# Row dot products moved from TensorE to VectorE, the final addition read from PSUM, and a new order of the graphs' steps on every engine

### What does this kernel compute?

```python
x = x + gat(relu(layernorm(x)), W, a, adj)     # x [64, 256, 512], adj [64, 256, 256]
x = x + mha(relu(layernorm(x)), adj, Wq, bq, Wk, bk, Wv, bv, Wo, bo)

def gat(h, W, a, adj):                         # W [512, 512], a [1024, 1]
    Wh = h @ W
    s_i, s_j = Wh @ a[:512, 0], Wh @ a[512:, 0]
    e = leaky(s_i[:, :, None] + s_j[:, None, :])            # leaky: slope 0.2
    e = where(adj > 0, e, -9e15)
    return leaky(softmax(e, axis=1) @ Wh)

def mha(h, adj, ...):                          # 8 heads of 64
    q, k, v = h @ Wq + bq, h @ Wk + bk, h @ Wv + bv
    logits = where(adj > 0, q @ k.T / sqrt(64), -1e9)       # of each head
    return relu((softmax(logits) @ v) @ Wo + bo)
```

### What was edited?

- Step S leaves TensorE, with the vectors W a that it needed and the work that made them at the beginning. The row terms are now made on VectorE: for each of the two row blocks of a graph, two multiplications of the 128x512 product WH in PSUM with a row of `a`, summed along the row (`row_dots`).
- The final step on VectorE (`y_linear`, `y_result`) writes its intermediate back to the PSUM bank of WO and reads it from there, and frees the bank only then. `mixed` is gone: ScalarE writes to `x1`, and GpSimd adds the input in place.
- `ot` has two buffers. The lags change: WH from 2 to 1, PV from 5 to 4; `PASSES_BEHIND` goes from 6 to 5; the ring has one place less per pass.
- The order of the steps within a pass is new on all five engines. Shown is TensorE's; the queue of the DMAs, GpSimd, ScalarE and VectorE are reordered as thoroughly. The transpose of the second layer's h (`transpose_h1`) is now the last of its pass in the DMA queue, of graph i - 2.

```diff
-PJ_ORDER = (("PV0", 5), ("PV1", 5), ("ZT", 2), ("WH0", 2), ("V0", 4), ("WH1", 2), ("V1", 4), ("Q0", 3), ("K0", 3),
-            ("AT0", 2), ("WO0", 5), ("WO1", 5), ("AT1", 2), ("Q1", 3), ("K1", 3), ("OB", 3), ("S", 1))
-PASSES_BEHIND = 6
+PJ_ORDER = (("V0", 4), ("ZT", 2), ("V1", 4), ("Q0", 3), ("K0", 3), ("Q1", 3), ("WO0", 5), ("WO1", 5), ("AT0", 2),
+            ("AT1", 2), ("K1", 3), ("OB", 3), ("WH0", 1), ("WH1", 1), ("PV0", 4), ("PV1", 4))
+PASSES_BEHIND = 5
...
-        wa = sb("wa", [P, KC, 2], F32)
...
+        a_rows = sb("a_rows", [P, 2, D], F32)
...
-        mixed = sb("mixed", [P, RT, D], F32)
...
-        ot = sb("ot", [P, 2, RT, KC, P], F16)
+        ot = [sb(f"ot{i}", [P, 2, RT, KC, P], F16) for i in range(2)]
...
+        dot_terms = z_neg[:].bitcast(F16)
...
             def transpose_o(g):
                 sp.wait_ge(o_lo_done, g + 1)
-                need_product(sp, "WO0", g - 1)
-                need_product(sp, "WO1", g - 1)
-                sp.dma_start_transpose(ot[:].rearrange("p t r c q -> p (t r c) q"),
-                                       o_parts[:].rearrange("p t n -> p (t n)")).then_inc(ot_landed, 16)
+                need_product(sp, "WO0", g - 2)
+                need_product(sp, "WO1", g - 2)
+                sp.dma_start_transpose(ot[g % 2][:].rearrange("p t r c q -> p (t r c) q"),
+                                       o_parts[:].rearrange("p t n -> p (t n)")).then_inc(ot_landed[g % 2], 16)
 
...
...
             def residual(g, r):
                 need_evicted(pool, f"AT{r}", g)
-                need(pool, y_done, 2 * (g - 2))
-                pool.tensor_tensor(x1[g % 3][:, r, :], mixed[:, r, :], x_in[g % 2][:, r, :], ALU.add).then_inc(x1_done, 1)
+                pool.tensor_tensor(x1[g % 3][:, r, :], x1[g % 3][:, r, :], x_in[g % 2][:, r, :], ALU.add).then_inc(x1_done, 1)
...
-            def attention_terms(g):
-                pe.wait_ge(h0t_landed[g % 2], 16 * (g // 2 + 1))
-                if g == 0:
-                    pe.wait_ge(wa_lo_done, 1)
-                dst, t = take_pj("S", g), h0t[g % 2]
-                for r in range(RT):
-                    both, heads = dst[:, 4 * r:4 * r + 4], dst[:, 4 * r:4 * r + 2]
-                    pe.matmul(both, t[:, 0, r, 0, :], wa_parts[:, 0, :, :], start=True, stop=False)
-                    for c in range(KC):
-                        pe.matmul(heads, t[:, 1, r, c, :], wa_hi[:, c, :], start=False, stop=False)
-                    for c in range(1, KC):
-                        last = pe.matmul(both, t[:, 0, r, c, :], wa_parts[:, c, :, :], start=False, stop=(c == KC - 1))
-                last.then_inc(pj_ready, 1)
-
...
-                need_evicted(pe, "S", g)
+                pe.wait_ge(s_done, 4 * (g + 1))
...
             def body(i):
-                if live(i - 5):
-                    probs_times_v(i - 5, 0)
-                    probs_times_v(i - 5, 1)
+                if live(i - 4):
+                    scores(i - 4, 1)
+                    project_v(i - 4, 0)
                 if live(i - 2):
                     spread_terms(i - 2)
-                if live(i - 4):
-                    scores(i - 4, 1)
-                if live(i - 2):
-                    project_wh(i - 2, 0)
-                if live(i - 4):
-                    project_v(i - 4, 0)
-                if live(i - 2):
-                    project_wh(i - 2, 1)
                 if live(i - 4):
                     project_v(i - 4, 1)
                 if live(i - 3):
                     project_qk(i - 3, "q", 0)
                     project_qk(i - 3, "k", 0)
-                if live(i - 2):
-                    mix_rows(i - 2, 0)
+                    project_qk(i - 3, "q", 1)
+                    scores(i - 3, 0)
                 if live(i - 5):
                     project_o(i - 5, 0)
-                if live(i - 3):
-                    scores(i - 3, 0)
-                if live(i - 5):
                     project_o(i - 5, 1)
                 if live(i - 2):
+                    mix_rows(i - 2, 0)
                     mix_rows(i - 2, 1)
                 if live(i - 3):
-                    project_qk(i - 3, "q", 1)
                     project_qk(i - 3, "k", 1)
                 if i == 3:
                     sum_out_bias()
                 if live(i - 1):
-                    attention_terms(i - 1)
+                    project_wh(i - 1, 0)
+                    project_wh(i - 1, 1)
+                if live(i - 4):
+                    probs_times_v(i - 4, 0)
+                    probs_times_v(i - 4, 1)
...
             def mix_leaky(g, r):
                 mixed_rows = product(f"AT{r}", g)
-                need(act, x1_done, 2 * (g - 1) + r + 1)
-                act.activation(mixed[:, r, :], mixed_rows, ACT.Prelu, scale=1 / WS ** 2,
+                if g >= 3:
+                    need_evicted(act, "WO1", g - 3)
+                act.activation(x1[g % 3][:, r, :], mixed_rows, ACT.Prelu, scale=1 / WS ** 2,
...
-            def s_sums(g):
-                need_product(dve, "S", g)
-                need_product(dve, "ZT", g - 1)
-                need(dve, z_leaky_done, g)
-                dve.tensor_reduce(s_terms[:], pj[:, bank("S", g), 0:4 * RT].rearrange("p (r part s) -> p r s part", part=2, s=2),
-                                  AX_X, ALU.add).then_inc(pj_free[bank("S", g)], 1)
+            def row_dots(g, r):
+
+                dve.wait_ge(wh_hi_done, 2 * g + r + 1)
+                if g == 0:
+                    dve.wait_ge(a_loaded, 16)
+                if r == 0:
+                    need(dve, z_leaky_done, g)
+                    need(dve, z_exp_done, g)
+                for s in range(2):
+                    need(dve, s_done, 4 * g + 2 * r + s - 1)
+                    dve.scalar_tensor_tensor(out=dot_terms[:, s, :], in0=pj[:, bank(f"WH{r}", g), :], scalar=1.0,
+                                             in1=a_rows[:, s, :], op0=ALU.mult, op1=ALU.mult,
+                                             accum_out=s_terms[:, r, s:s + 1]).then_inc(s_done, 1)
 
...
             def y_linear(g, r):
                 need_product(dve, f"WO{r}", g)
+                if g == 0:
+                    need_evicted(dve, "OB", 0)
+                rows = pj[:, bank(f"WO{r}", g), :]
+                dve.scalar_tensor_tensor(out=rows, in0=rows, scalar=1 / WS ** 2, in1=out_bias[:], op0=ALU.mult,
+                                         op1=ALU.add).then_inc(y_linear_done, 1)
+
+            def y_result(g, r):
+                dve.wait_ge(y_linear_done, 2 * g + r + 1)
                 need(dve, y_stored, 16 * g)
-                dve.scalar_tensor_tensor(out=y_out[:, r, :], in0=pj[:, bank(f"WO{r}", g), :], scalar=1 / WS ** 2, in1=out_bias[:],
-                                         op0=ALU.mult, op1=ALU.add).then_inc(pj_free[bank(f"WO{r}", g)], 1)
-
-            def y_result(g, r):
-                need_evicted(dve, f"WO{r}", g)
-                dve.scalar_tensor_tensor(out=y_out[:, r, :], in0=y_out[:, r, :], scalar=0.0, in1=x1[g % 3][:, r, :],
-                                         op0=ALU.max, op1=ALU.add).then_inc(y_done, 1)
+                dve.scalar_tensor_tensor(out=y_out[:, r, :], in0=pj[:, bank(f"WO{r}", g), :], scalar=0.0, in1=x1[g % 3][:, r, :],
+                                         op0=ALU.max, op1=ALU.add).then_inc(pj_free[bank(f"WO{r}", g)], 1)
 
...
-            def attention_vectors():
-                dve.wait_ge(w_loaded["gat"], 16)
-                dve.wait_ge(a_loaded, 16)
-                for c in range(KC):
-                    for s in range(2):
-                        if c:
-                            dve.wait_ge(wa_summed, 2 * (c - 1) + s + 1)
-                        dve.scalar_tensor_tensor(out=wa_prod[:, s, :], in0=w_raw["gat"][:, c, :], scalar=WS, in1=a_rows[:, s, :],
-                                                 op0=ALU.mult, op1=ALU.mult, accum_out=wa[:, c, s:s + 1]).then_inc(wa_summed, 1)
```

More of the change, by code:

```diff
@@ L194, in build @@
         o_lo_done = sem("o_lo_done")
-        ot_landed = sem("ot_landed")
-        y_done = sem("y_done")
+        ot_landed = [sem(f"ot_landed{i}") for i in range(2)]
+        y_linear_done = sem("y_linear_done")
         y_stored = sem("y_stored")
@@ L266, in transpose_o @@
                 sp.wait_ge(o_lo_done, g + 1)
-                need_product(sp, "WO0", g - 1)
-                need_product(sp, "WO1", g - 1)
-                sp.dma_start_transpose(ot[:].rearrange("p t r c q -> p (t r c) q"),
-                                       o_parts[:].rearrange("p t n -> p (t n)")).then_inc(ot_landed, 16)
+                need_product(sp, "WO0", g - 2)
+                need_product(sp, "WO1", g - 2)
+                sp.dma_start_transpose(ot[g % 2][:].rearrange("p t r c q -> p (t r c) q"),
+                                       o_parts[:].rearrange("p t n -> p (t n)")).then_inc(ot_landed[g % 2], 16)
             def store_y(g):
-                sp.wait_ge(y_done, 2 * (g + 1))
+                for r in range(RT):
```

(153 more changed lines are left out.)

152 lines of the change are left out of this document (23 added, 129 removed).

### What does the profiler show before the change?

How to read it: one execution, slowest core, us unless ns; L and a number is a source line. 1 busy time by engine, 2 the same in 40 slices (tenths; PEclk the granted TensorE clock), 3 DMA queues, 4 the chain that set the end, 5 groups by cost and what they waited for, 6 DMA issues and landing times.

```text
span 2328.0 us, 60540 instructions
## 1 busy us (share of the span) xinstructions
PE 2260.9 (97%) x21900; PEld 1481.6 (64%) x21900; DVE 1290.7 (55%) x5147; ACT 1568.6 (67%) x4040; POOL 1646.5 (71%) x1225
## 2 busy tenths in 40 slices
PE   2999999999999999999999999999999999999996
PEld 1666666666666666666666666666666666666664
DVE  4555655555556556556556456456556555555553
ACT  3767667667667677676676676676676676676662
POOL 4677777676776776776776776776777777777762
PEclk8999999999999999999999999999999999999998
DMA  5576786776667677677677767767767767767654
GB/s 167 113 152 137 153 152 137 150 151 144 146 148 149 140 155 145 139 153 148 141 151 153 141 147 152 146 145 150 149 137 154 153 136 154 154 136 149 147 112 107
DMA packets 1023688, 337.14 MB, mean 145 GB/s; under 512 B 971424, under 2 KB 987808, under 8 KB 1023392
## 3 DMA queue, kind: packets, MB, share of 16 engines
q1 hardware_dynamic: 1023392, 333.27, 69.0%
HBM read 56.37 MB, written 33.55 MB: 39 GB/s over the span
## 4 chain that ended last, share of the span: by engine, by line
PE 93%; POOL 2%; issue 1%; DVE 1%; DMA 1%; ACT 1%; SPq 0%; POOLq 0%; DVEq 0%; ACTq 0%
PE pj L427 28%; PE pj L428 28%; PE pj L429 28%; PE lg L513 8%; PE pj L468 1%; DMA x_in<-in_x_dram 1%; DMA ot<-o_parts 1%; PE pj L456 1%; POOL p_parts L365 1%; PE pj L458 0%; POOL o_parts L376 0%; POOL x L360 0%; DVE y_out L874 0%; POOL o_parts L372 0%; DVE stats L765 0%
## 5 line engine op out<-in xcount | busy, mean ns | idle before, releaser
L660 ACT ACTIVATE p_exp<-scores_neg,negmax 128x256 f32<-128x256 f32 x1024 | 507.8, 498 | 268.4 <-DVE negmax L829 265.1
L365 POOL TENSOR_TENSOR p_parts<-p_exp,p_parts 128x1024 f16<-128x1024 f32 x256 | 546.5, 2135 | 21.7 <-ACT p_parts L669 21.6
L360 POOL TENSOR_TENSOR x<-mixed,x_in 128x512 f32<-128x512 f32 x128 | 160.1, 1272 | 360.1 <-DVE y_out L858 347.5
L829 DVE CUSTOM_DVE_ANT_0 scores_neg<-lg,mask 128x256 f32<-128x256 f32 x1024 | 387.2, 420 | 0.4 <-issue 0.3
L756 DVE TENSOR_TENSOR wh_lo<-pj,wh_hi 128x512 f16<-128x512 f32 x128 | 87.8, 686 | 388.8 <-ACT wh_hi L602 388.8
L345 POOL TENSOR_TENSOR h_parts<-hn,h_parts 128x1024 f16<-128x1024 f32 x128 | 272.8, 2131 | 10.3
L427 PE MATMUL pj<-h1t,w_hi_q 128*128 128x256 f16 x1024 | 279.2, 273 | 0.9 <-DMA h1t<-h_parts 0.8
L429 PE MATMUL pj<-h1t,w_lo_q 128*128 128x256 f16 x1024 | 279.1, 273 | 0.0
L428 PE MATMUL pj<-h1t,w_hi_q 128*128 128x256 f16 x1024 | 279.1, 273 | 0.0
L427 PE MATMUL pj<-h1t,w_hi_k 128*128 128x256 f16 x1024 | 279.1, 273 | 0.0
L429 PE MATMUL pj<-h1t,w_lo_k 128*128 128x256 f16 x1024 | 279.1, 273 | 0.0
(11 more groups left out here) (115 smaller groups left out, 6283.3 us busy)
## 6 DMA issues: line engine op xcount, KB each, us to landing
x_in<-in_x_dram SPq DMA_DIRECT2D x64, 512.0 KB, 4.2
out_dram<-y_out SPq DMA_DIRECT2D x64, 512.0 KB, 5.1
adj_in<-in_adj_dram SPq DMA_DIRECT2D x64, 256.0 KB, 3.3
pt<-p_parts SPq DMA_TRANSPOSE x256, 3.9
p_exp<-in_L_gnn_W_dram SPq DMA_DIRECT2D x1, 1024.0 KB, 7.5
scores_neg<-in_L_gnn_Wq_dram SPq DMA_DIRECT2D x1, 1024.0 KB, 10.4
maskt<-mask SPq DMA_TRANSPOSE x64, 2.5
h0t<-h_parts SPq DMA_TRANSPOSE x64, 4.4
```

What stands on the lines that cost most here:

```text
L360: pool.tensor_tensor(x1[g % 3][:, r, :], mixed[:, r, :], x_in[g % 2][:, r, :], ALU.add).then_inc(x1_done, 1)
L365: pool.tensor_tensor(p_parts[k % 2][:, 1, :], p_exp[:, k % 2, :, :].rearrange("p j n -> p (j n)"), p_parts[k % 2][:, 0, :], ALU.subtract). ...
L660: last = act.activation(p_exp[:, k % 2, s, :], scores_neg[:, k % 2, s, :], ACT.Exp, bias=negmax[:, k % 2, s:s + 1], scale=-1.0, accum_out= ...
L829: last = dve.tensor_tensor_reduce(out=scores_neg[:, k % 2, s, :], in0=lg[:, k % 2, j, r * N:(r + 1) * N], in1=mask[g % 4][:, r, :], scale= ...
```

### What were the times without the change?

| what | value |
| --- | --- |
| time, median of 3 runs | 2331.2 us (2326.48 to 2332.91) |
| the profiled execution: its time, and the span of its trace | 2329.82 us, 2328.0 us |
| TensorE clock granted, mean | 0.993 of full speed |
| PE busy | 2260.9 us, 97% |
| PEld busy (weight loads, beside PE) | 1481.6 us, 64% |
| DVE busy | 1290.7 us, 55% |
| ACT busy | 1568.6 us, 67% |
| POOL busy | 1646.5 us, 71% |
| DMA engines, mean share in use | 69% |

### What happened to the run time?

The kernel now needs 0.76% less time.

The kernel after takes 2312.3 us (2310.76 to 2314.23), the kernel before 2330.8 us beside it: a ratio of 0.9924 with a 95% interval of 0.9906 to 0.9941, or 18 us less. The forecast was 2298 us, 33 us less. So the direction and the range held, and 14 us of the forecast gain are missing.

What follows compares the result with a forecast made beforehand. The prediction took TensorE to bound the kernel: 2331.2 us, less 25.6 us for the removed small matmuls and 8 us at the start and end, makes 2298 us, with a range of 2283 to 2335 us.

Steps and rivals of the forecast that it cites:

- TensorE sets the pace: In the middle of the kernel TensorE is busy 1,018.06 of 1,020 us, so a removed instruction saves its own issue distance.
- The size of the step: On TensorE, removing the small matmuls that made the row terms saves 0.40 us per graph, 25.6 us over 64 graphs.
- VectorE's added work is off the path: Four row dots per graph add about 2.9 us on VectorE, share 56% to about 64%, costing no time.
- The start and the end: Filling and draining the pipeline get shorter: 6 us saved at the start and 2 us at the end.
- the chain of the first graph stays: At the start, the first graph's chain from WH through both attentions remains, while WH starts a pass earlier.
- The way to the other side: New orders leave TensorE waiting 1 us per pass, for instance for h1's transposes: 2362 us; chance of slower 0.19.

### Why was the prediction right in direction and 14 us too low?

**Main cause.** The kernel is 18 us faster because 16 small matmuls per graph left TensorE, which is busy nearly without a gap in the passes: put back into the kernel after, they take 24.5 us (ratio 1.0029 instead of 0.9924), and the distance from graph to graph rises by the 0.40 us that they last. The gain is no larger because the change loses time at the ends, for two reasons at the start. The adjacency of the first graph is queued behind the first weights, GpSimd stands 5.58 us on it with the first h behind, and TensorE begins at 24.0 us; with this load alone moved ahead of the weights the kernel takes 2303.0 us instead of 2312.3 us. And the first graph's row terms now wait for WH; by the traces this makes TensorE's way from its first product to the first attention product 3.6 us longer.

**TensorE sets the pace, and each of its microseconds counts.** The prediction took this from a TensorE that was busy for 1018.06 of 1020 us before the change. It is right for the kernel after (1020.00 us of 1020.00 busy). It is not a property of TensorE's load alone: in the old order, with the small step cut out and nothing put in its place, only 0.15 of the 0.40 us per graph came through, and the waits listed in the middle rose from 4 to 15 us. The old order was fully busy with a reserve of about nothing; 2.6 us of waits for the same GpSimd product were already in its trace, and could have been read as that.

**The size of the step.** 0.40 us per graph was forecast from the distance of two starts, and 0.40 us was measured, 25 ns for each of the 16 matmuls. The passes gave 0.515 us per graph, since the new order also removed two small delays that the sum had left out. Before, the first attention product started on average 190 ns after the product ahead of it, where 109 ns is the distance without a wait; part of this is the 3.8 us of idle time in the middle, of which none is left. And the second matmul of ZT started 139 ns after the first, where after the change it is 109 ns; why, no run shows. Together they make 0.11 us per graph, 7 us in all.

**VectorE's added work is off the path.** Right. The prediction took 0.75 us for a dot, its sum included; two follow each other at 0.61 us. VectorE went from 56% to 65% in the passes. What the dots delay is the low part of the same product, which frees the PSUM bank that TensorE needs next: it is there 2.3 us early. With every dot computed twice, 2.4 us more per graph, this reserve was gone and the distance rose by 0.06 us per graph. A share of 65% would not have told that; the time between the release of the bank and its next use does.

**The start and the end: the step that failed.** The prediction took 6 us saved at the start and 2 us at the end, from the work that was removed there, and held that the chain of the first graph stays. In the old order, with the row terms left out, the ends did get 9.3 us shorter. In the new order they cost 89.7 us instead of 75.8 us, and the first Q of graph 0, up to which both kernels have done the same work but for the small matmuls, starts at 69.2 us instead of 63.1 us. Two steps were wrong.

First, the first product was set by another chain once the work on W a was gone: load of the adjacency, mask, parts of h, transpose. It was hidden before behind that work, and the change moved its load behind the weights. This is worth 9 us of the time.

Second, the chain of the first graph did not stay. Before, the row terms came from h alone, so they were there ahead of WH, and the softmax ran beside WH. Now they are made from WH, and ZT, the softmax and the first attention product stand behind it. TensorE's first product and its first attention product (start us, us), in the kernel before and then in the kernel after with the adjacency loaded first:

```profile
21.06 0.16 PE L454 MATMUL pj<-wa_parts,h0t 128*128 128x4 f16 x1 [21.06 <-DVE wa_parts L879]
39.80 0.59 PE L427 MATMUL pj<-wh_hi,p_hi 128*128 128x512 f16 x1 [7.19 <-DVE wh_lo L756]
```

```profile
17.23 0.61 PE L421 MATMUL pj<-w_hi_gat,h0t 128*128 128x512 f16 x1 [17.23 <-DMA h0t<-h_parts]
39.82 0.58 PE L421 MATMUL pj<-wh_hi,p_hi 128*128 128x512 f16 x1 [11.45 <-POOL p_lo L351]
```

The first product comes 3.8 us earlier, and the first attention product at the same time: the way between them grew from 18.7 to 22.6 us (22.3 us in the kernel after). Counted from WH, as the prediction does, it grew from 14.4 to 22.3 us. So even with the loads in the better order the start gains nothing: TensorE idles 44.2 us of the first 180 us before, 51.1 us after, and 44.6 us after with the adjacency first. The row dots do stand in this chain: with each of them computed twice the way grew by another 3.1 us, to 25.4 us. How many of the 3.6 us they make by themselves, and how many the softmax that no longer runs beside WH, no run separates.

With the adjacency first the ends still cost 5 us more than before. TensorE's idle time after 2200 us accounts for 3 of them, 22.4 us instead of 19.1 us. Most of that is one wait ahead of the last graph's products of probabilities and V, 4.8 us instead of 2.0 us, and no run tests it. The rest, under 2 us, goes with a granted clock of 0.95 instead of 1.00 between 60 and 120 us and is not traced further.

**Luck in the number.** The passes gave 7 us more than forecast and the ends 22 us less. The first error hides a third of the second, and the forecast is 14 us off rather than 22 us.

**The way to the other side.** A wait in every pass, for instance for the transposes of h1, did not come about: in the kernel after TensorE waits 2.3 us in all for them, at the start and the end.

**One thing for another.** The new order gave 64 x (35.04 - 34.68) = 23 us in the passes against the old one without the small step, and cost 89.7 - 66.5 = 23 us at the ends. That is why the removal alone, with nothing in its place, and the whole change measure the same (2311.1 and 2312.3 us).

### What carries over to other kernels?

Read the chain that sets the first product from the timeline of the start, as a chain of its own: cutting the work that ended last there brings only as much as the next chain allows, and an order written for the steady passes also decides in which order the first loads queue. Where a value is made from a later product than before, as the row terms here, the first graph pays for it in full. Where the bounding engine is fully busy, look how long before their use its inputs are ready, since time taken from it is gained only up to that reserve. A run with the removed work put back measures the removal in the new order, and a run with it cut from the old order shows whether the old order could have used it.

### What did the runs show of the hardware?

- GpSimd can be held while VectorE makes several instructions in a row. A power of 128x2 elements took 0.7 us by itself, 2.90 us when it ended 0.6 us behind the first, and 7.31 us when it ended 0.6 us behind the third of VectorE's three subtractions with both inputs in SBUF (128x2048, 2.28 us each), in kernels whose start was the same up to there. In two others it took 0.71 us beside the first. That VectorE holds it is read from these ends; no run takes the subtractions away. The Trainium skill, "SBUF — State Buffer", section "Who interferes with whom", says that a VectorE instruction with two SBUF inputs contends with a GpSimd instruction that reads SBUF, and that the port pair they share is an exclusive lock. The traces agree, and they show that the one that waits need not get its turn between two of the other's instructions. So two kernels with the same start differed by some 3 us there, as much as the experiments on the start were to measure.
- A wait of 0.04 us before a product showed as no idle time in the matmuls of TensorE. It is seen in the gap of the weight loads (0.34 us), in the distance of the starts (0.26 instead of 0.22 us) and, over 59 graphs, in the distance of the passes (34.74 instead of 34.68 us).
- Matmuls of 2 or 4 columns started 25 ns apart: 16 of them, put back, cost 0.40 us per graph.
